# Cross attention scores with the keys on partitions, maxima and sums by short transposes and spreading products, and another prologue

## The chip, the cores and the metric

The program runs on 8 cores of one Trainium2 chip, two of the 16 batch items on each, with no exchange between them. The metric is device time of the slowest core in microseconds (us), lower is better.

## The reference

x is (16, 64, 256), the context (16, 1601, 256), with a mask on context keys. What matters, cut:

```python
def xattn(ctx, latents, mask, ...):            # 16 heads of 64
    xn, ln_lat = layer_norm(ctx, g1, b1), layer_norm(latents, g2, b2)
    q = ln_lat @ Wq
    k, v = split(concat([xn, ln_lat], axis=1) @ Wkv)      # 1601 + 64 keys
    weight = where(full_mask, (q * s) @ (k * s).T, -max)  # per head
    return (softmax(weight) @ v) @ Wout
x = x + xattn(ctx, layernorm(x), mask, ...)
x = x + causal_self_attention(layernorm(x))    # 16 heads of 16, rope
x = x + moe(layernorm(x))                      # 4 experts of 1024, top 2, gelu, constants c of the biases
```

All of it is in f32. Large products run as three products of rounded high and low parts.

## The kernel before

Each core has B = 2 batch items b of 64 latents. Wk is folded into the queries (16 heads x 64 latents = 1024 columns of 256 numbers per item, tile qkT), Wv is applied behind the attention, so keys and values are the same normalised context rows. There are 13 tiles of 128 rows (CH); the last context row, the centre, is subtracted from the others and stands outside.

The stage `prologue` loads x, weights and rows, normalises the latents, and forms the queries (L484) and, in `cross_attention`, the absorbed queries (L826, L683, L756). GpSimd takes the deviations (L304), centres rows (L341, partly on VectorE) and applies the gain (L353); ScalarE normalises (L313); TensorE transposes the rows into keyT (L794), ScalarE rounds them (L656) and VectorE writes the low part (L705).

`cross_attention` runs one list, SCHEDULE, on TensorE, ScalarE and VectorE. An entry A is a score unit: queries on partitions, 416 keys as moving columns, three products for each half of the 256 numbers (L197, in `split_pair`). VectorE adds the mask and takes the maximum of the unit (L721). When a row of 1665 is complete ScalarE exponentiates it in place with a sum (L661) and VectorE scales it (L733). T transposes four 128 x 128 blocks of prob into PSUM (L777), ScalarE rounds them into probT (L640), VectorE writes the low part (L692). V multiplies the value tile with probT, six products of 512 columns (L197 too, out `bank`, in `probT,val`). K, Q, R, N, H, S, G are keys, queries and the preparation of the next item's rows. O writes the output half to o_all (L667, L738).

`tail` has the value weights (L1074), output weights (L1085), self attention, and the experts (L1173, L1191), nearly all of it one chain. warm_up (L204) puts transposes of the identity between waits. GpSimd sums the constants of the experts in `expert_constant_sum` (L493 to L497), the last expert's and the biases (L953, L955) in the tail ahead of the second deviation (L941); L1201 spreads the sum over partitions.

The lines that set the order of the prologue's transfers are:

```python
        sp.wait_ge(lat_done, 1)
        sp.dma_start(F.lat_scratch.rearrange("b l d -> (b l) d"), lat[:, :]).then_inc(lat_out, 16)
        F.load_rows(sp, 0, 1)
...
        F.load_rows(sp, 0, 2)
        F.load_mask(sp, 0)
...
        sp.wait_ge(lat_out, 16)
        F.load_rows(sp, 0, 3)
```

## Time and profile before

| | |
|---|---|
| median of 3 runs | 275.4 us (274.71 to 276.24) |
| span of the profiled execution, slowest core | 274.3 us |
| spans of the 8 cores | 267.7 to 274.3 us |
| TensorE busy | 252.3 us, 92% |
| VectorE busy | 159.6 us, 58% |
| ScalarE busy | 112.4 us, 41% |
| GpSimd busy | 111.6 us, 41% |

PE is TensorE, PEld its weight loads, DVE VectorE, ACT ScalarE, POOL GpSimd, SP the engine that issues most transfers; SPq, POOLq are their queues. L12 is line 12 of the kernel before. The busy time of a group with several forms mixes shapes, so shapes are kept apart below. The chain of work is followed back from the last instruction, each step to what released it; "issue" is time in which nothing that the profile shows was waited for. PEclk is the granted clock as a share of 2.4 GHz.

### The profile page before, as it was taken

What the parts mean: (1) busy time and instruction counts of PE and PEld (TensorE: products, weight loads), DVE (VectorE), ACT (ScalarE), POOL (GpSimd) and SP (SyncE); (2) the same over time, 40 slices, a digit from 0 to 9 for tenths busy, and PEclk for the clock granted to TensorE, in tenths of its full rate; (3) what the DMA queues carried; (4) which work ended last, traced back from release to release, by engine and by line L of the source; (5) the groups of instructions that cost most, each with busy time, mean ns of one, the idle gap of its engine ahead of it and who ended that gap; (6) DMA issues with size and microseconds to landing.
All of it is one profiled execution on the core that took longest, in us unless ns stands there. A gap on an engine that the chain in (4) does not pass through costs nothing.

```text
span 274.3 us, 4143 instructions; the slowest of 8 cores (267.7 to 274.3 us)
## 1 busy us (share of the span) xinstructions
PE 252.3 (92%) x1547; PEld 222.6 (81%) x1547; DVE 159.6 (58%) x422; ACT 112.4 (41%) x210; POOL 111.6 (41%) x99
## 2 busy tenths in 40 slices
PE   5565799969999999999999999999999999989996
PEld 4574699859999888899989999887888758779994
DVE  1444696896999578556656487654332137535231
ACT  1245665664456854252544441543331001126330
...
GB/s 64 236 254 169 1 1 22 76 76 115 171 0 0 208 102 0 2 0 1 2 0 0 111 45 0 2 159 285 354 158 174 0 0 2 2 0 0 2 0 19
DMA packets 12683, 19.32 MB, mean 70 GB/s; under 512 B 1380, under 2 KB 10101, under 8 KB 12664
## 3 DMA queue, kind: packets, MB, share of 16 engines
...
q8 instruction: 12, 0.20, 0.3%
q14 instruction: 7, 0.06, 0.1%
...
## 4 chain that ended last, share of the span: by engine, by line
PE 80%; DMA 6%; POOL 5%; DVE 4%; issue 2%; SPq 2%; ACT 1%; POOLq 0%; DVEq 0%
PE bank L197 53%; PE bank L777 8%; DMA stage<-in_ctx 4%; PE late_bank L1173 4%; PE late_bank L1191 3%; PE sbank L1191 3%; DMA b2x<-in_b2x 2%; PE bank L794 2%; POOL cpart L496 1%; PE sbank L1173 1%; POOL cpart L493 1%; PE late_bank L1085 1%; PE sbank L1074 1%; DVE qkT L756 1%; PE bank L826 1%
## 5 line engine op out<-in xcount | busy, mean ns | idle before, releaser
L197 PE MATMUL bank<-probT,val 128*128 128x512 f32 x312 | 84.3, 407 | 0.4 <-ACT o_all L667 0.4
L197 PE MATMUL bank<-keyT,qkT 128*128 128x416 f32 x384 | 79.9, 358 | 3.4 <-DVE keyT L705 3.0
L197 PEld LDWEIGHTS bank<-keyT,qkT 128*128 128x128 f32 x384 | 72.0, 191 | 7.2 <-issue 3.2
L197 PEld LDWEIGHTS bank<-probT,val 128*128 128x128 f32 x312 | 55.0, 189 | 10.1 <-issue 0.6
L640 ACT ACTIVATE probT<-bank 128x512 fp32r<-128x512 f32 x52 | 30.9, 596 | 69.6 <-PE bank L777 69.6
L692 DVE TENSOR_TENSOR probT<-bank,probT 128x512 fp32r<-128x512 f32 x52 | 35.8, 689 | 27.8 <-ACT probT L640 27.8
L610 POOL TENSOR_TENSOR val<-stage,val 128x1024 fp32r<-128x1024 f32 (+1 forms) x8 | 15.9, 1996 | 41.8 <-ACT val L675 41.8
L721 DVE CUSTOM_DVE_ANT_0 prob_low<-bank,bias 128x416 f32<-128x416 f32 x32 | 18.8, 588 | 13.1 <-PE bank L197 12.9
L721 DVE CUSTOM_DVE_ANT_0 prob_high<-bank,bias 128x416 f32<-128x416 f32 x32 | 18.5, 586 | 7.1 <-PE bank L197 7.1
L304 POOL TENSOR_TENSOR rstd<-veps,neghalf 128x4 f32<-128x4 f32 (+2 forms) x8 | 9.1, 1143 | 28.2 <-DVE veps L292 28.2
L496 POOL TENSOR_TENSOR cpart<-cpart 128x512 f32<-128x512 f32 (+1 forms) x16 | 18.2, 1139 | 1.3
L777 PE MATMUL bank<-ident,prob_low 128*128 128x128 f32 x104 | 15.6, 272 | 2.5 <-issue 2.5
L313 ACT ACTIVATE stage<-stage,shift,rstd 128x256 f32<-128x256 f32 (+1 forms) x28 | 15.0, 603 | 5.2 <-POOL shift L305 5.2
L777 PEld LDWEIGHTS bank<-ident,prob_low 128*128 128x128 f32 x104 | 12.9, 140 | 4.8 <-issue 2.8
L493 POOL TENSOR_TENSOR cpart<-w,gb 128x1024 f32<-128x1024 f32 x8 | 15.8, 1976 | 0.5
L284 DVE BATCH_NORM_STATS2 stats<-stage 128x6 f32<-128x256 f32 x28 | 10.1, 413 | 10.1 <-DMA stage<-in_ctx 10.1
L661 ACT ACTIVATE prob_low<-prob_low,negmax 128x1665 f32<-128x1665 f32 x8 | 13.5, 1685 | 5.7 <-DVE negmax L726 5.7
L777 PE MATMUL bank<-ident,prob_high 128*128 128x128 f32 x104 | 15.5, 272 | 0.0
L661 ACT ACTIVATE prob_high<-prob_high,negmax 128x1665 f32<-128x1665 f32 x8 | 13.5, 1689 | 4.8 <-DVE negmax L726 4.8
L353 POOL TENSOR_TENSOR stage<-stage,g 128x1024 f32<-128x1024 f32 x6 | 14.4, 2419 | 2.5 <-PE bank L794 2.4
L777 PEld LDWEIGHTS bank<-ident,prob_high 128*128 128x128 f32 x104 | 12.9, 139 | 2.7
L941 POOL TENSOR_TENSOR rstd<-ve,neghalf 128x1 f32<-128x1 f32 x2 | 1.1, 554 | 34.1 <-DVE ve L968 34.1
...
## 6 DMA issues: line engine op xcount, KB each, us to landing
...
```

The source lines that it names most:

```text
L197: mm = pe.matmul(out, weights(a), moving(b), start=first and n == 0, stop=last and n == 2)
L313: act.activation(self.raw[s, c, :], self.raw[s, c, :], ACT.Identity, bias=self.shift[s, m:m + 1], scale=self.rstd[s, m:m + 1]).then_inc(se ...
L353: pool.tensor_tensor(rows, rows, self.W["g1"][:, :].unsqueeze(1).to_broadcast([P, 4, D]), ALU.mult).then_inc(self.gain_done[g], 1)
L493: link(pool.tensor_tensor(cpart[:, :, :], W["w2"][e][:, t:t + half, :], W["gb"][:, e, t:t + half].unsqueeze(2).to_broadcast([P, half, D]), ...
L496: link(pool.tensor_tensor(cpart[:, 0:n, :], cpart[:, 0:n, :], cpart[:, n:2 * n, :], ALU.add))
L610: pool.tensor_tensor(val[:, a:z, 1, :], raw[:, a:z, :], val[:, a:z, 0, :].bitcast(F32), ALU.subtract).then_inc(val_done, 1)
L640: act.activation(probT[:, n % PSPLIT, 0, :], t_bank[n % 2][:, :], ACT.Copy).then_inc(t_high, 1)
L661: act.activation(prob(i), prob(i), ACT.Exp, bias=negmax[:, i:i + 1], accum_out=psums[:, i:i + 1]).then_inc(exp_done, 1)
L692: dve.tensor_tensor(probT[:, n % PSPLIT, 1, :], t_bank[n % 2][:, :], probT[:, n % PSPLIT, 0, :].bitcast(F32), ALU.subtract).then_inc(t_don ...
L721: apart(dve.tensor_tensor_reduce(out=prob(i)[:, s], in0=s_bank[SCORE_BANK[SCORE[b, i, j]]][:, 0:QTR], in1=W["bias"][:, s], scale=1.0, scal ...
L777: mm = pe.transpose(t_bank[n % 2][:, t * P:(t + 1) * P], prob(4 * h + t)[:, c * P:(c + 1) * P], ident[:, :])
L1191: mm = pe.matmul(e_bank[e], hid[:, e, t, :], w2[e][:, t, :], start=t == 0, stop=t == HT - 1)
```

## The change

Scores are formed with the keys on partitions. There are four blocks q (item, half of the heads) of 512 columns, 13 tiles each. A tile S is again six products, now with a 128-key tile of keyT as the fixed operand and 512 query columns moving. ScalarE copies it with the mask as a bias per partition into sT; VectorE keeps a running maximum over tiles. X transposes the running maxima (four 128 x 128), VectorE reduces them and writes a diagonal, M multiplies a matrix of ones with it, so that the column's maximum stands on all partitions. D subtracts it (VectorE, 7 spans per block, in sT), E exponentiates (ScalarE), H rounds into probT (ScalarE), L subtracts for the low part (GpSimd), sum adds the tile to a running sum in a PSUM bank (VectorE). Y and R do for the sums what X and M do for the maxima; the scale is applied to the output (O) instead of the probabilities. V is as before. The transposes of prob, its scaling, and the masked custom maximum are gone. TensorE, ScalarE, VectorE and GpSimd each get a list of their own.

The mask comes as one byte per partition and tile. In the prologue g2, b2, g1, b1 and the centre row come on one partition and are spread by products with a row of ones; the latents no longer pass through DRAM; Wq comes in two halves, and the order of transfers is new. Constants of experts 0 and 2 are summed on VectorE (const), those of 1 and 3 by products in the tail in the place of most warm-ups (`constants`), and the sum is read ahead of the gates instead of behind hidden 5. The loads of three biases, b2e and x wait for the last low part and sum.

```diff
+BLOCKS = 2 * B
+TILES = BLOCKS * CH
+RING = 3
+COLS = 512
+FIRST = 2 * CH
+SCORES = [(q, c) for a, z in ((0, 4), (4, 8), (8, 13)) for q in range(2) for c in range(a, z)]
+SCORES += [(q, c) for q in range(2, BLOCKS) for c in range(CH)]
+SCORE = {t: n for n, t in enumerate(SCORES)}
+SPANS = [(0, 1), (1, 3), (3, 5), (5, 7), (7, 9), (9, 11), (11, 13)]
+SPAN_OF = [n for n, (a, z) in enumerate(SPANS) for _ in range(a, z)]
...
+ORDER = plan("""
+    Q0 Q1 K0.0.0 K0.0.1 q1 S0 Q2 S1 Q3 S2 K0.1.0 S3 K0.1.1 S4 S5 S6 S7 K0.2.0 S8 K0.2.1 S9 S10 K0.3.0 S11 S12 S13 S14 S15
+    K1.0.0 S16 K1.0.1 S17 S18 S19 K1.1.0 S20 K1.1.1 S21 S22 X0 S23 S24 M0 K1.2.0 K1.2.1 S25 K1.3.0 V0 X1 S26 V1 V2 M1 S27
+    V3 S28 V4 S29 V5 V6 S30 V7 S31 V8 S32 V9 S33 V10 Y0 V11 S34 V12 R0 S35 S36 V13 V14 S37 V15 S38 V16 S39 V17 V18 S40 X2
+    V19 S41 M2 V20 S42 V21 S43 V22 V23 Y1 S44 V24 S45 V25 R1 S46 S47 V26 V27 S48 V28 S49 V29 V30 S50 V31 S51 V32 V33 X3
+    V34 V35 M3 V36 Y2 V37 V38 R2 V39 V40 V41 V42 V43 V44 V45 V46 V47 V48 V49 Y3 V50 V51 R3
+""")
...
+SCALAR = plan("""
+    qT0 norm0.13 norm0.0 norm0.1 norm0.2 norm0.3 Q0 Q1 K0.0.0 K0.0.1 val0.0 qT1 S0 norm0.4 norm0.5 norm0.6 norm0.7 Q2 S1
...
+    K1.0.1 S17 S18 S19 K1.1.0 norm1.8 norm1.9 norm1.10 S20 K1.1.1 norm1.11 norm1.12 S21 S22 S23 S24 K1.2.0 K1.2.1 E0.0 H0
+    M0 S25 K1.3.0 E0.1 H1 H2 E0.2 H3 S26 H4 E0.3 H5 E0.4 S27 H6 E0.5 S28 H7 S29 E0.6 H8 H9 S30 H10 M1 S31 E1.0 H11 E1.1
...
+VECTOR = plan("""
+    moments0.4.0 moments0.0.0 moments0.0.1 centre0.0 moments0.1.0 Q0 K0.0.0 K0.0.1 moments0.1.1 Q1 moments0.2.0
+    moments0.2.1 moments0.3.0 S0 Q2 S1 Q3 S2 K0.1.0 centre0.3 S3 K0.1.1 S4 moments1.4.0 S5 S6 moments1.0.0 S7 K0.2.0 S8
+    moments1.0.1 K0.2.1 S9 moments1.1.0 S10 K0.3.0 moments1.1.1 S11 S12 S13 S14 moments1.2.0 S15 K1.0.0 moments1.2.1 S16
+    K1.0.1 S17 moments1.3.0 S18 S19 K1.1.0 S20 K1.1.1 centre1.3 S21 X0 S22 S23 S24 D0.0 K1.2.0 K1.2.1 D0.1 sum0 D0.2 S25
+    sum1 K1.3.0 X1 D0.3 sum2 S26 sum3 D0.4 sum4 D0.5 S27 sum5 sum6 S28 D0.6 sum7 S29 sum8 sum9 sum10 sum11 sum12 S30 D1.0
+    const0.0 const0.1 D1.1 S31 D1.2 S32 D1.3 sum13 S33 sum14 Y0 D1.4 sum15 S34 D1.5 O0 sum16 S35 sum17 sum18 S36 sum19
+    sum20 D1.6 S37 sum21 sum22 S38 sum23 sum24 sum25 S39 const0.2 const0.3 const0.4 const0.5 const0.6 const0.7 X2 S40
...
+POOL = plan("""
+    dev0.0 ck0 gain0.0 lo0.0 dev0.1 dev0.2 centre0.1 dev0.3 centre0.2 gain0.1 lo0.1 gain0.2 dev1.0 lo0.2 ck1 centre1.0
+    dev1.1 lo0.3 gain1.0 centre1.1 dev1.2 dev1.3 gain1.1 centre1.2 gain1.2 L0 L1 L2 L3 L4 L5 L6 L7 L8 L9 L10 L11 L12 L13
+    L14 L15 L16 L17 L18 L19 lo1.0 L20 L21 L22 L23 lo1.1 L24 L25 L26 L27 lo1.2 L28 lo1.3 L29 L30 L31 L32 L33 L34 L35 L36
...
         sp.dma_start(x[:, :], ins["x"]).then_inc(x_in, 16)
-        sp.dma_start(g2[:, :], ins["g2"].partition_broadcast(P)).then_inc(g2_in, 16)
-        sp.dma_start(b2[:, :], ins["b2x"].partition_broadcast(P)).then_inc(g2_in, 16)
-        F.load_centre(sp, 0)
+        sp.dma_start(pack[:, 0:4 * D], ins["pack"]).then_inc(pack_in, 16)
+        sp.dma_start(pack[:, 4 * D:5 * D], ins["ctx"][0, LAST:N, :]).then_inc(pack_in, 16)
         F.load_rows(sp, 0, 0)
-        sp.dma_start(wq[:, :, :], ins["wq"].rearrange("(k p) n -> p k n", p=P)).then_inc(wq_in, 16)
-        sp.wait_ge(lat_done, 1)
-        sp.dma_start(F.lat_scratch.rearrange("b l d -> (b l) d"), lat[:, :]).then_inc(lat_out, 16)
+        wq_rows = ins["wq"].rearrange("(k p) n -> p k n", p=P)
+        wk_rows = ins["wkT"].rearrange("(k p) n -> p k n", p=P)
+        sp.dma_start(wq[:, :, 0:INNER // 2], wq_rows[:, :, 0:INNER // 2]).then_inc(W["wq_in"][0], 16)
+        sp.dma_start(wk[:, 0:PAIRS // 2, :], wk_rows[:, 0:PAIRS // 2, :]).then_inc(W["wk_in"][0], 16)
         F.load_rows(sp, 0, 1)
-        sp.dma_start(W["g1"][:, :], ins["g1"].partition_broadcast(P)).then_inc(g1_in, 16)
-        sp.dma_start(W["g1col"][:, :], ins["g1col"]).then_inc(W["g1col_in"], 16)
-        wk_rows = ins["wkT"].rearrange("(k p) n -> p k n", p=P)
-        sp.dma_start(wk[:, 0:PAIRS // 2, :], wk_rows[:, 0:PAIRS // 2, :]).then_inc(W["wk_in"][0], 16)
         F.load_rows(sp, 0, 2)
-        F.load_mask(sp, 0)
-        sp.dma_start(W["b1x"][:, :], ins["b1x"].partition_broadcast(P)).then_inc(b1x_in, 16)
-        sp.wait_ge(lat_out, 16)
         F.load_rows(sp, 0, 3)
+        sp.dma_start(wq[:, :, INNER // 2:INNER], wq_rows[:, :, INNER // 2:INNER]).then_inc(W["wq_in"][1], 16)
         sp.dma_start(wk[:, PAIRS // 2:PAIRS, :], wk_rows[:, PAIRS // 2:PAIRS, :]).then_inc(W["wk_in"][1], 16)
...
+        pe.wait_ge(pack_in, 32)
+        row = W["ones"][0:1, :]
+        pe.matmul(gb2_bank[:, :], row, pack[:, 0:2 * D], start=True, stop=True).then_inc(gb2_full, 1)
+        pe.matmul(centre0, row, pack[:, 4 * D:5 * D], start=True, stop=True).then_inc(centre_full, 1)
+        pe.matmul(gb1_bank[:, :], row, pack[:, 2 * D:4 * D], start=True, stop=True).then_inc(gb1_full, 1)
...
+                    dve.wait_ge(maxed, SCORE[q, c - 1] + 1)
+                    dve.scalar_tensor_tensor(out=most[:, :], in0=src[:, :], scalar=mask, in1=most[:, :], op0=ALU.add, op1=ALU.max
+                                             ).then_inc(maxed, 1)
...
+                dve.tensor_tensor(sT[q % 2][:, a:z, :], sT[q % 2][:, a:z, :],
+                                  stat_bank[q % 2][:, :].unsqueeze(1).to_broadcast([P, z - a, COLS]), ALU.subtract
+                                  ).then_inc(shifted, 1)
...
+                    dve.tensor_tensor(total[:, :] if c == CH - 1 else sum_bank[:, :], sum_bank[:, :], sT[q % 2][:, c, :], ALU.add
+                                      ).then_inc(summed, 1)
...
+                    mm = split_pair(pe, out[:, :], lambda s: keyT[:, k, s, c * P:(c + 1) * P], lambda s: columns(q, k, s),
+                                    k == 0, k == KD - 1)
+                mm.then_inc(score_full, 1)
...
+            if kind == "X":
+                q, = at
+                if q == 0:
+                    pe.wait_ge(qk_low, 8)
+                upto(pe, scale_done, q - 1)
+                pe.wait_ge(maxed, SCORE[q, CH - 1] + 1)
+                for t in range(4):
+                    mm = pe.transpose(stat_bank[q % 2][:, t * P:(t + 1) * P], running[q % 2][:, t * P:(t + 1) * P], ident[:, :])
+                mm.then_inc(top_full, 1)
+            if kind == "M":
+                q, = at
+                pe.wait_ge(top_diag, q + 1)
+                pe.matmul(stat_bank[q % 2][:, :], ones[:, :], diag[:, :, :].rearrange("p t n -> p (t n)"), start=True, stop=True
+                          ).then_inc(shift_full, 1)
...
+        def constants(n):
+            if todo[0] == (TAILED[0], 0):
+                pe.wait_ge(W["gb_done"], 1)
+                pe.wait_ge(W["c_step"], 1 + 8 * (E4 - len(TAILED)))
+                pe.matmul(c_bank, ones[:, :], cacc[:, :], start=True, stop=False)
+            for e, t in todo[:n]:
+                if t == 0:
+                    pe.wait_ge(w2_in[e], 16)
+                pe.matmul(c_bank, gb[:, e, t:t + 1].to_broadcast([P, P]), w2[e][:, t, :], start=False, stop=False)
+            del todo[:n]
 
         pe.wait_ge(wt_in["wv"], 16)
         for half in range(2):
```

## Rows read from the trace of the kernel before

**Rows 1.** The page: busy time, share and instructions; shares of the chain by engine

```profile
PE 252.3 (92%) x1547; PEld 222.6 (81%) x1547; DVE 159.6 (58%) x422; ACT 112.4 (41%) x210; POOL 111.6 (41%) x99
...
PE 80%; DMA 6%; POOL 5%; DVE 4%; issue 2%; SPq 2%; ACT 1%; POOLq 0%; DVEq 0%
```

**Rows 2.** Windows: stretch, length, busy time per engine, granted clock, DMA share, GB/s

```profile
10.00:15.00 5.00, 2.35 (x13) 2.11 (x12) 1.93 (x10) 0.90 (x3) 1.03 (x1) 0.82 0.93 282
...
15.00:20.00 5.00, 4.21 (x25) 4.24 (x26) 2.70 (x11) 3.16 (x6) 0.99 (x3) 0.66 0.83 233
...
60.00:90.00 30.00, 29.23 (x162) 26.79 (x163) 26.94 (x91) 16.52 (x29) 13.62 (x12) 1.00 0.23 65
...
180.00:210.00 30.00, 29.57 (x160) 24.41 (x159) 12.85 (x19) 9.55 (x16) 6.21 (x6) 1.00 0.67 224
```

**Rows 3.** The chain in order of time, cross attention: start, us, what

```profile
29.38 3.83 PE bank L197 x12
...
35.32 2.26 PE bank L197 x12
...
58.28 2.49 issue
...
89.38 0.44 PE bank L777 x4
...
89.82 1.39 PE bank L197 x6
...
206.82 4.14 PE bank L197 x18
```

**Rows 4.** The same chain, the tail

```profile
210.96 3.64 PE sbank L1074 x64
...
214.60 1.05 PE late_bank L1080 x2
...
240.43 0.53 POOL rstd L941
...
253.68 0.43 PE sbank L1201 x2
```

**Rows 5.** Groups by line and shape: busy us, mean ns, idle before and releaser

```profile
L692 DVE TENSOR_TENSOR probT<-bank,probT 128x512 fp32r<-128x512 f32 x52 | 35.8, 689 | 27.8 <-ACT probT L640 27.8
...
L640 ACT ACTIVATE probT<-bank 128x512 fp32r<-128x512 f32 x52 | 30.9, 596 | 69.6 <-PE bank L777 69.6
...
L284 DVE BATCH_NORM_STATS2 stats<-stage 128x6 f32<-128x256 f32 x28 | 10.1, 413 | 10.1 <-DMA stage<-in_ctx 10.1
...
L705 DVE SCALAR_TENSOR_TENSOR keyT<-bank,g1col,keyT 128x512 fp32r<-128x512 f32 x12 | 8.3, 743 | 1.3 <-ACT keyT L656 1.3
...
L496 POOL TENSOR_TENSOR cpart<-cpart 128x512 f32<-128x512 f32 x8 | 10.9, 1367 | 0.6
...
L675 ACT ACTIVATE val<-stage 128x1024 fp32r<-128x1024 f32 x6 | 6.4, 1058 | 1.3 <-POOL stage L353 1.3
...
L341 DVE TENSOR_TENSOR stage<-stage 128x1024 f32<-128x1024 f32 x3 | 3.9, 1294 | 0.0
```

**Rows 6.** Timelines of PE, DVE, ACT and POOL: start, us, instruction [idle before <-releaser]

```profile
10.54 0.36 ACT L461 ACTIVATE latT<-bank 128x256 f32<-128x256 f32 x1
...
19.38 1.85 POOL L304 TENSOR_TENSOR rstd<-veps,neghalf 128x4 f32<-128x4 f32 x1 [3.93 <-DVE veps L292]
...
23.09 1.16 PE L826 MATMUL bank<-qT,wk 64*128 64x128 f32 x16 [2.14 <-DMA wk<-in_wkT]
...
24.33 1.41 DVE L284 BATCH_NORM_STATS2 stats<-stage 128x6 f32<-128x256 f32 x4 [3.97 <-DMA stage<-in_ctx]
...
26.70 1.00 POOL L304 TENSOR_TENSOR rstd<-veps,neghalf 128x4 f32<-128x4 f32 x1
...
47.82 2.38 POOL L610 TENSOR_TENSOR val<-stage,val 128x1024 fp32r<-128x1024 f32 x1
...
239.50 0.15 DVE L968 TENSOR_SCALAR ve<-mv 128x1 f32<-128x1 f32 x1
```

More of the change, by code:

```diff
@@ L167 @@
[L167 to L180 removed]
+TAILED = (1, 3)
+BLOCKS = 2 * B
+TILES = BLOCKS * CH
@@ new lines, in cross_attention @@
+    keys_done, k_full = F.keys_done, F.k_full
+    keyT, val, qkT, o_all, bias, ident, ones = (W[n] for n in ("keyT", "val", "qkT", "o_all", "bias", "ident", "ones"))
+    sT = W["sT"]
+    probT = sb("probT", [P, RING, 2, COLS], F32R)
+    x0T = sb("x0T", [P, B, KD], F32)
+    running = [sb(f"running{n}", [P, COLS], F32) for n in range(2)]
+    diag = sb("diag", [P, 4, P], F32)
+    total = sb("total", [P, COLS], F32)
+    scale = sb("scale", [P, COLS], F32)
+    seed = sb("seed", [P, COLS], F32)
@@ new lines, in _ @@
+        step = Link(dve, sem("dve_step"))
+        centre0 = bank[6][:, 0:D]
+        for kind, *at in VECTOR:
+            if kind == "moments":
+                F.moments(dve, *at, centre0)
+            if kind == "centre":
+                F.centre(dve, step, *at)
+            if kind == "const":
+                e, t = at
+                n = 1 + t + HT * [e for e in range(E4) if e not in TAILED].index(e)
+                dve.wait_ge(W["gb_done"], 1)
+                dve.wait_ge(W["w2_in"][e], 16)
+                dve.wait_ge(W["c_step"], n)
+                dve.scalar_tensor_tensor(out=W["cacc"][:, :], in0=W["w2"][e][:, t, :], scalar=W["gb"][:, e, t:t + 1],
+                                         in1=W["cacc"][:, :], op0=ALU.mult, op1=ALU.add).then_inc(W["c_step"], 1)
+            if kind == "Q":
@@ L1161, in _ @@
         mm.then_inc(S["xn2T_full"], 1)
-        warm_up(pe, W, bank[6], 4)
+        constants(1)
+        pe.matmul(c_bank, ones[0:E4, :], W["b2e"], start=False, stop=True).then_inc(S["c_full"], 1)
         pe.wait_ge(S["xn2T_done"], 1)
@@ L1287 @@
     mask = flat("mask_BxS2_bk0")
-    mask = np.concatenate([mask[:, :TAIL].reshape(B_ALL, P, CPP).transpose(0, 2, 1).reshape(B_ALL, TAIL), mask[:, TAIL:]], 1)
+    lay12 = np.ones((B_ALL, P), mask.dtype)
+    for b in range(B_ALL):
+        lay12[b, rest(b % B)] = mask[b, TAIL:LAST]
+    last = np.repeat(mask[:, LAST:], P, 1)
+    mask = np.concatenate([mask[:, :TAIL].reshape(B_ALL, P, CPP), lay12[:, :, None], last[:, :, None]], 2).astype(np.uint8)
     half = np.arange(DH // 2, dtype=np.float32)
```

846 lines of the change are left out of this document (397 added, 449 removed), and 4 rows, old and new, of the table FIRST.

## The prediction

> **What bounds the kernel now.** I read the page's busy times and the summary of its chain first: TensorE is busy 92% of the span and carries 80% of the chain that ended last, VectorE is at 58%, ScalarE and GpSimd at 41% each [rows 1]. A change that lightens TensorE shows in the time as long as none of the other three takes its place. Then the windows: from 60 to 90 us TensorE is busy 29.2 of 30 us while VectorE is at 26.9; from 180 to 210 it is 29.6 against 12.9 [rows 2]. VectorE's slack is thus not even over the stretch. Last the chain in order of time. It stands on TensorE from the first score product at 29.38 us to the last value product, which ends at 206.82 + 4.14 = 210.96 us: 181.6 us. In it six products of 512 columns take 1.39 us, six of 416 columns 2.26 / 2 = 1.13 us, a step of four transposes 0.44 us, and the longest hole is 2.49 us ahead of the first transposes [rows 3]. Work by these prices: 64 score units x 1.13 = 72.3, 52 value steps x 1.39 = 72.3, 52 transpose steps x 0.44 = 22.9, 12 key steps x 0.44 = 5.3 and two absorbed-query steps 2.2, together 175.0; so some 6.6 us of the 181.6 are holes. Ahead of it lies a prologue of 29.4 us, behind it a tail of 63.3 us.
>
> **What TensorE loses and gains.** The 52 transpose steps go: -22.9 us. 64 score units become 52 tiles of six 512-column products, 52 x 1.39 = 72.3: nothing changes. For each of the four blocks of 512 (head, query) columns come four transposes of the running maxima and four of the sums, 2 x 0.44, and two products of a ones matrix with a diagonal. Such a plain f32 product of 512 columns is nearest to the bias product at 214.60, 1.05 us [rows 4]; with a full 128-row contraction it can't be less, and the f32r price of 0.23 us does not apply. Added: 4 x (0.88 + 2.10) = 11.9 us. **Net on TensorE -11.0 us**, all of it in a stretch where the chain is TensorE.
>
> **What the others gain.** Per tile of 512 columns, with the nearest rows for each [rows 5]: VectorE takes the running maximum out of PSUM (L705, 0.74), subtracts the shift (half of L341's 1024 elements, 0.65) and adds to the running sum (L692, 0.69), 2.08 us; ScalarE copies the scores with the mask bias (L640, 0.60), exponentiates (half of L675, 0.53) and rounds (0.55), 1.7 us; GpSimd subtracts the rounded part (L496 at 512 elements, 1.37 at most; between the 256- and 1024-element rows I get 1.28). Gone are L692's 35.8 us of transposed low parts, the masked maxima of L721 and the scaling of whole rows at L733 on VectorE, and L640's 30.9 us and the row exponentials of L661 on ScalarE.
>
> Stage one, from the first score to the first broadcast of maxima (M0): TensorE has 25 scores 34.8, 10 key steps 4.4, two absorbed-query steps 2.2, X0 0.4 and M0 1.05, together 42.8 us. VectorE has in the same list 25 maxima 18.6, key low parts 6.4, query low parts 2.8, the moments of most rows of both batches 12.4 (0.41 a row tile and the small ones behind, about 0.6 together, for 21 of the 28 tiles), two small centrings 2.2, X0 1.4: 43.8. ScalarE: 25 copies 15, 23 normalisations at about 0.52 12, keys and queries 8.5, rounding of the values 3.6: about 41 with the rest. GpSimd up to its first low part: 14 passes over 1024 elements at 2.4 (as the low part at 47.82) 33.6, five deviations at 1.6 with their shift (1.00 to 1.85 [rows 6]) 8, and 4 of small ones: 46, started some 5 us before the first score. All four engines are within a few per cent of each other, in fixed orders, so here I expect holes. Two I can place. ScalarE has the rounding of values 0 (which waits for GpSimd's gain behind the first key transposes) ahead of the first score copy, and GpSimd does deviations and centring of rows 4 to 7 only after that rounding's low part; K0.1.0 then comes about 2 us late. And V0 needs M0, then D0.0 0.69, E0.0 0.6, H0 0.57 and L0 1.3, while L0 stands behind gain1.2, which waits for a key transpose placed after M0: 0.9 + 2.4 + 1.3 + semaphores = 4.7 us, of which K1.2.0, K1.2.1, S25 and K1.3.0 cover 2.7. That is a hole of 2.0 us.
>
> Stage two, from M0 to V12: TensorE 2.7 + 13 values + 9 scores + 2.0 = 35.2 us; VectorE 7 + 5 shift steps 14.1, 16 sums 11, 10 maxima 7.4, keys 2, X1 and Y0 3, constants 1: 38.7 by the means of single instructions, some 36.5 with the overlap seen in 1.41 us for four statistics of 0.41 [rows 5, 6]. VectorE is the later one by 1 to 3 us. In the two stages behind it TensorE leads again: V13 to R1 37.4 against 34, V26 to R2 29.4 against 25, and at the end 18 against 13.
>
> **Holes**: 2 for the second key group, 2 in the rest of stage one, 2 at V0, 2 in stage two, 2 later, 10 us in all against 6.6 before. Bounds: 4 (only those whose cause I can name) and 18 (the 10% that a stage of four equally loaded engines may lose, over 165 us). I take 10.
>
> **Prologue.** The DMA order changes: six broadcasts (five of 128 KB and the mask of 200 KB) and the round trip of the latents through DRAM go, and so does SP's wait for the latents, behind which the second row group, the keys' weights and the third row group were issued. The statistics of the third group waited for their rows until 24.33, and the first absorbed-query product for its weights until 23.09 [rows 6]. Without them 1.7 MB precede the first of these products; at the 233 to 282 GB/s that two windows of the prologue show [rows 2] they are there by 11 us. What is late next is the chain of small steps. b1 lands, the two tables load and latT is written at about 11 as before [rows 6]; two more f32 products of 512 columns and one of 256 stand ahead of the latents' transposes, 2.6 us at full clock and twice that at the 0.66 that was granted at 15 to 20 us [rows 2]. Query half 0 ends at 14 to 17.5, its copy 0.6, the five normalisations 2.6, centring 1.2: first keys at 18.5 to 22. Then Q and K copies on ScalarE and VectorE, with two halves of moments between them, end at 25 to 28.5. **First score at 26.5 instead of 29.4: -2.9 us**, between -5 and 0. Nearly all transfers of rows are off the path; VectorE's order puts the moments of the second group behind a centring, so the early rows are not used early.
>
> **Tail.** R3 stands behind V51 and is in the sum above. From V51's end: R3 1.05, its copy 0.6, two products with the scale at 0.69, the bias 0.69, with semaphores 3.95 us, while R3 and the first half of L1074 (3.64 / 2 [rows 4]) cover 2.9: +1.05. Two constant products (0.43 each by L1201 [rows 4]) ahead of the wait for xn: +0.86. The bias product behind xn2T instead of warm-ups: +0.4. L1201 itself leaves the path behind the first expert: -0.43. GpSimd's sums at L493 to L955 held the deviation back until 240.43 [rows 4], but VectorE's variance was ready at 239.65 anyway [rows 6], so without them only 0.7 us go. The other constant products replace warm-ups of the same length. Sum: +1.2 us. The 16 constants on VectorE, of 256 columns (0.4 to 0.5 each, by L284 of the same width [rows 5]), are in its loads above, about 7.5 us. The four bias loads and x move behind the last low part: five issues at 0.4 and 2.2 us to land are 4.4 us, against some 7 us until they are read: covered, and 1 to 2 us if a load is slow.
>
> **Sum**: 210.96 - 11.0 - 2.9 + 3.4 = 200.5 for the end of R3, + 63.3 + 1.2 = 265.0 us span of the slowest core, 9.3 less than 274.3. The median of the runs before, 275.4, is 1.1 above that span, so **I predict 266.0 us**.
>
> **Rival A, few holes**: the orders fit, 4 us of holes and a first score at 24.5: 265.0 - 6 - 2 = 257, time 258. For it: each list interleaves so that an operand is produced two tiles ahead. Against it: stage one leaves no engine any slack.
>
> **Rival B, VectorE becomes the bound.** By means of single instructions it has 43.8 + 116 = 160 us from the first score to Y3; with 6 us in which it must wait (first score, M0, last exponentials) and 3.8 for V50, V51 and R3 the stretch ends at 26.5 + 160 + 6 + 3.8 = 196.3, only 4 us ahead of TensorE's 200.5. If its instructions take 8% more, the end is 209 and the time 275: no change. For it: from 60 to 90 us VectorE is at 26.9 of 30 already. Against it: four statistics take 1.41 us where their single times sum to 1.65 [rows 5, 6]. The Trainium skill, page VectorE: DVE Perf Modes, section The DRAIN you can't avoid, says that the next instruction does not start until the pipeline is empty; by that rule the loads are the plain sums above, and the 1.41 us disagree with it in part. I give this case 270 to 277.
>
> **Rival C, slower: the running sum in place in PSUM.** No row of before shows VectorE writing PSUM, let alone reading and writing one bank in one instruction, 48 times. Its cost lies between 0.69 (a PSUM read with an SBUF write) and twice that, 1.38, if reading and writing take turns. VectorE's end of 196.3 grows by 48 for each us; the gain is gone at (274.3 - 64.5 - 196.3) / 48 = 0.28 us more, a sum of 0.97. At 1.38 the time is 196.3 + 33 + 64.5 + 1.1 = 295. I take 0.69, as every 512-element row of VectorE lies at it whether it reads PSUM or SBUF [rows 5].
>
> **Rival D, GpSimd becomes the bound.** Beside a VectorE centring with two SBUF inputs the deviation at 19.38 took 1.85 us, at 26.70 it took 1.00 [rows 6]. If that held for all of VectorE's work, low parts of 1.3 would go to 1.8, and from V32 to V51, where values come one behind another at 1.39, 20 x 0.4 = 8 us would be added: 274. Against it: the low part of values at 47.82 took 2.38, its usual time, beside VectorE work that reads PSUM, as all of the new per-tile work does. The Trainium skill, page GPSIMD Engine Reference, section Specifications, names two SBUF inputs or a two-port mode as the condition of the contention; by that rule only the constants and first sums slow GpSimd, where it has slack, and these rows agree.
>
> **How the numbers follow.** My forecast (261 to 270) 0.50; A (255 to 261) 0.20; B and D (270 to 277) 0.20; C or another doubled step (over 277) 0.10. The range 257 to 275 leaves out about 0.06 below and 0.14 above. A measurement can tell about 0.5%, 274.0 to 276.8, from no change: faster 0.83, same 0.06, slower 0.11.
>
> **What would show it.** Right: the chain on TensorE from about 26.5 to 200, VectorE at 75 to 85% of that stretch with the sum at 0.69 us, holes near K0.1.0 and V0 of 2 us each, TensorE's products with the diagonals at 1.05. Wrong: sums or shifts well above 0.7 per tile, VectorE in the chain for tens of us, a granted clock below 1.00 behind 60 us, a first score outside 24 to 29, or a hole of several us between V51 and the second half of L1074.

## The result, and the profile after

The changed kernel takes 283.9 us (median of 4 runs, 283.5 to 284.2) against 275.7 us for the kernel before on the same chip: a ratio of 1.033, 95% interval 1.029 to 1.037. It is slower by 8 us, where 266.0 us was predicted. Its profiled execution has a span of 282.4 us on the slowest core.

The page of the changed kernel: busy times, then shares of the chain that ended last.

```profile
PE 252.7 (90%) x1288; PEld 196.1 (69%) x1288; DVE 198.4 (70%) x344; ACT 151.8 (54%) x259; POOL 125.3 (44%) x103
...
PE 57%; DVE 15%; issue 12%; ACT 7%; POOL 6%; DMA 2%; DVEq 0%; POOLq 0%; ACTq 0%; SPq 0%
```

TensorE's share of the chain fell from 80% [rows 1] to 57%, VectorE's rose from 4% to 15%. VectorE's busy time rose by 39 us. The groups of the new work, by line and shape (busy us, mean ns, idle before), answer [rows 5]:

```profile
L678 DVE SCALAR_TENSOR_TENSOR running<-bank,bias,running 128x512 f32<-128x512 f32 x48 | 35.8, 745 | 7.4 <-ACT sT_high L582 3.9 <-ACT sT_low L582 3.0
...
L542 POOL TENSOR_TENSOR probT<-sT_low,probT 128x512 fp32r<-128x512 f32 x26 | 34.1, 1314 | 24.8 <-ACT probT L603 24.3
...
L717 DVE TENSOR_TENSOR bank<-bank,sT_high 128x512 f32<-128x512 f32 x22 | 15.3, 694 | 1.4
...
L699 DVE TENSOR_TENSOR sT_low<-sT_low,bank 128x1024 f32<-128x1024 f32 x12 | 14.4, 1208 | 0.7 <-issue 0.7
L642 DVE SCALAR_TENSOR_TENSOR cacc<-w,gb,cacc 128x256 f32<-128x256 f32 x16 | 14.2, 888 | 1.5
...
L220 DVE TENSOR_SCALAR negmean<-mv 128x4 f32<-128x4 f32 x4 | 2.5, 624 | 0.1
```

The first four lie where they were expected, at 0.745, 1.31, 0.69 and 0.60 us a tile. The last two don't: 256 columns of a constant take 0.89 us, more than 512 columns of a maximum, and a negation of four numbers per partition takes 0.62.

TensorE's timeline (start, us, instruction, idle before it and what ended that), the first score, the largest holes and the tail:

```profile
26.01 1.63 PE L123 MATMUL bank<-qkT,keyT 128*128 128x512 f32 x6 [2.92 <-DVE qkT L649]
...
42.67 6.96 PE L123 MATMUL bank<-qkT,keyT 128*128 128x512 f32 x18 [5.25 <-DVE running L678]
...
90.70 1.64 PE L123 MATMUL bank<-probT,val 128*128 128x512 f32 x6 [1.48 <-issue]
...
149.15 1.13 PE L808 MATMUL bank<-diag,ones 128*128 128x512 f32 x2 [3.03 <-DVE diag L688]
...
219.32 1.97 PE L1074 MATMUL late_bank<-o_all,wv 128*64 128x128 f32 x32 [1.10 <-ACT o_all L616]
```

Behind the hole of 5.25 us, 18 products take 6.96 us; in e_all (below), where the clock was granted in full, they take 4.38. The windows (stretch, busy time per engine, granted clock, DMA share, GB/s) say why, and show two more such places, behind the hole of 3.03 us and in the tail; the whole tail had 1.00 before:

```profile
34.00:42.00 8.00, 3.42 (x16) 2.21 (x14) 6.68 (x7) 5.49 (x10) 4.85 (x2) 0.96 0.00 0
42.00:46.00 4.00, 3.33 (x8) 2.65 (x9) 1.93 (x3) 0.68 (x2) 2.38 (x1) 0.50 0.74 65
46.00:50.00 4.00, 3.63 (x12) 2.54 (x10) 0.90 (x3) 1.34 (x3) 0.00 (x0) 0.72 0.86 190
...
148.00:156.00 8.00, 6.85 (x21) 5.17 (x22) 7.43 (x12) 3.05 (x5) 1.53 (x1) 0.79 0.00 0
...
244.00:248.00 4.00, 4.00 (x16) 3.11 (x15) 1.03 (x4) 0.38 (x1) 0.00 (x0) 0.73 0.00 0
```

TensorE idled for more than half of 34 to 42 us, and from 42 to 46 its clock was granted at the lower level, 1.2 GHz.

Cut into stages and set against the prediction, whose sum was 265.0 us (46.8 is the 42.8 us of stage one with its two holes of 2; 127.2 is what is left of 200.5, the predicted end of R3; the columns are in us):

| stage of the profiled execution | predicted | measured | |
|---|---|---|---|
| start to first score | 26.5 | 26.0 | -0.5 |
| stage one, to the end of M0 | 46.8 | 59.7 | +12.9 |
| end of M0 to the end of R3 | 127.2 | 130.6 | +3.4 |
| tail | 64.5 | 66.1 | +1.6 |

Three quarters of the miss of 17.4 us lie in stage one. The hole at 42.67 us ends with VectorE. Its timeline there, GpSimd's and ScalarE's:

```profile
36.95 2.07 DVE L265 TENSOR_TENSOR stage<-stage 64x256 f32<-64x256 f32 x1 [1.25 <-ACT stage L243]
39.05 2.45 DVE L266 TENSOR_TENSOR stage<-stage,g1b 64x256 f32<-64x256 f32 x1
41.53 0.42 DVE L267 TENSOR_TENSOR stage<-lat,xn 64x256 f32<-64x256 f32 x1
```

```profile
36.37 2.37 POOL L261 TENSOR_TENSOR stage<-stage 128x1024 f32<-128x1024 f32 x1 [2.44 <-ACT stage L243]
38.70 2.52 POOL L274 TENSOR_TENSOR stage<-stage,g1b 128x1024 f32<-128x1024 f32 x1
42.39 2.38 POOL L536 TENSOR_TENSOR val<-stage,val 128x1024 fp32r<-128x1024 f32 x1 [1.17 <-ACT val L625]
```

```profile
41.25 1.06 ACT L625 ACTIVATE val<-stage 128x1024 fp32r<-128x1024 f32 x1 [2.46 <-POOL stage L274]
```

Three steps of the same 64x256 shape, all with two inputs in SBUF: the first ends at 39.02 and the second at 41.50 us, 0.3 us behind the end of GpSimd's instruction beside it (38.74 and 41.22); the third, beside nothing, takes 0.42. At the same time ScalarE stands for GpSimd's gain (L274) ahead of the rounding val0.1, with the copies of scores 5 to 7 behind it. Right behind, VectorE stands once more, for item 1's centre row, whose load waits until the shared tile is free:

```profile
49.06 0.43 DVE L213 BATCH_NORM_STATS2 stats<-stage 128x6 f32<-128x256 f32 x1 [5.13 <-DMA stage<-in_ctx]
```

And the six constants in a row ahead of the hole of 3.03 us, on VectorE, take 1.2 us each:

```profile
140.48 7.23 DVE L642 SCALAR_TENSOR_TENSOR cacc<-w,gb,cacc 128x256 f32<-128x256 f32 x6
```

**Theory 1**: VectorE stands at placed causes (the steps with two SBUF inputs, the shared centre tile, the constants), and TensorE waits behind it. **Theory 2**: four engines with equal loads in fixed orders lose this time anyway, and whichever cause is removed the next takes its place.

### The profile page after: what moved, and what is told of

Same layout as the page of the kernel before. It is cut to its first block, busy times and chain, and to the rows that moved or that the text cites. A ratio compares the mean times of both kernels' runs of the same rounds, so it can differ in the third digit from the quotient of the medians.

```text
span 282.4 us, 3768 instructions; the slowest of 8 cores (276.5 to 282.4 us)
## 1 busy us (share of the span) xinstructions
PE 252.7 (90%) x1288; PEld 196.1 (69%) x1288; DVE 198.4 (70%) x344; ACT 151.8 (54%) x259; POOL 125.3 (44%) x103
## 4 chain that ended last, share of the span: by engine, by line
PE 57%; DVE 15%; issue 12%; ACT 7%; POOL 6%; DMA 2%; DVEq 0%; POOLq 0%; ACTq 0%; SPq 0%
PE bank L123 33%; PE late_bank L1175 4%; DVE running L678 3%; ACT stage L243 3%; PE bank L130 3%; DMA stage<-in_ctx 2%; PE late_bank L1193 2%; PE sbank L1193 2%; DVE cacc L642 2%; DVE bank L717 2%; POOL val L536 2%; DVE stage L265 2%; PE sbank L1175 1%; PE late_bank L1085 1%; POOL rstd L233 1%
## 5 line engine op out<-in xcount | busy, mean ns | idle before, releaser
L123 PE MATMUL bank<-qkT,keyT 128*128 128x512 f32 x312 | 85.7, 417 | 12.0 <-DVE running L678 9.1
L123 PEld LDWEIGHTS bank<-qkT,keyT 128*128 128x128 f32 x312 | 59.6, 196 | 30.1 <-DVE running L678 11.9
L542 POOL TENSOR_TENSOR probT<-sT_low,probT 128x512 fp32r<-128x512 f32 x26 | 34.1, 1314 | 24.8 <-ACT probT L603 24.3
L542 POOL TENSOR_TENSOR probT<-sT_high,probT 128x512 fp32r<-128x512 f32 x26 | 34.2, 1330 | 21.2 <-ACT probT L603 21.2
L678 DVE SCALAR_TENSOR_TENSOR running<-bank,bias,running 128x512 f32<-128x512 f32 x48 | 35.8, 745 | 7.4 <-ACT sT_high L582 3.9
L582 ACT ACTIVATE sT_high<-bank,bias 128x512 f32<-128x512 f32 x26 | 17.8, 684 | 15.8 <-PE bank L123 15.8
L274 POOL TENSOR_TENSOR stage<-stage,g1b 128x1024 f32<-128x1024 f32 x6 | 14.5, 2413 | 21.3 <-PE bank L775 21.3
L582 ACT ACTIVATE sT_low<-bank,bias 128x512 f32<-128x512 f32 x26 | 17.7, 681 | 11.2 <-PE bank L123 11.2
L603 ACT ACTIVATE probT<-sT_high 128x512 fp32r<-128x512 f32 x26 | 16.2, 627 | 12.9 <-PE bank L123 12.8
L603 ACT ACTIVATE probT<-sT_low 128x512 fp32r<-128x512 f32 x26 | 16.3, 629 | 10.9 <-PE bank L123 10.6
L536 POOL TENSOR_TENSOR val<-stage,val 128x1024 fp32r<-128x1024 f32 (+1 forms) x8 | 15.9, 1985 | 3.9 <-ACT val L625 3.9
L699 DVE TENSOR_TENSOR sT_low<-sT_low,bank 128x1024 f32<-128x1024 f32 (+1 forms) x14 | 15.8, 1132 | 0.7 <-issue 0.7
L642 DVE SCALAR_TENSOR_TENSOR cacc<-w,gb,cacc 128x256 f32<-128x256 f32 x16 | 14.2, 888 | 1.5
```

The lines of the kernel that those rows point to most:

```text
L123: mm = pe.matmul(out, weights(a), moving(b), start=first and n == 0, stop=last and n == 2)
L274: pool.tensor_tensor(rows, rows, self.W["g1"].unsqueeze(1).to_broadcast([P, 4, D]), ALU.mult).then_inc(self.gain_done[g], 1)
L536: pool.tensor_tensor(val[:, a:z, 1, :], raw[:, a:z, :], val[:, a:z, 0, :].bitcast(F32), ALU.subtract).then_inc(val_done, 1)
L542: pool.tensor_tensor(probT[:, v % RING, 1, :], sT[q % 2][:, c, :], probT[:, v % RING, 0, :].bitcast(F32), ALU.subtract).then_inc(low_done, 1)
L582: act.activation(sT[q % 2][:, c, :], ring_bank((kind, n))[:, :], ACT.Identity, bias=bias[:, q // 2, c:c + 1]).then_inc(copied, 1)
L603: act.activation(probT[:, v % RING, 0, :], sT[q % 2][:, c, :], ACT.Copy).then_inc(high_done, 1)
```

## The experiments

All were timed beside the kernel before on the same chip, in three batches (medians of before 274.2, 275.4 and 274.6 us, and 273.9 for the last run; 275.7 for the changed kernel above). Ratios are to that, with 95% intervals. A difference in us between runs of different batches carries the shift of these medians with it, up to 1.8 us; the ratios do not. Stages and holes are those of the one profiled execution.

### Single causes out of the changed kernel

**e_centre**, the centre row of item 1 in a tile of its own, loaded at once:

```diff
-        for g in range(4):
-            sp.wait_ge(self.keys_done[g], b)
-        sp.wait_ge(self.xn0_done, b)
-        sp.dma_start(self.raw[:, 13, :], ...)
+        sp.dma_start(self.raw[:, 13 + b, :], ...)
```

> The changed kernel, but the centre row of item 1 has a tile of its own and is loaded at once, not behind the keys of item 0. Theory 1 (places): in the changed kernel VectorE stood 5.1 us in front of this row (its transfer was issued at 42.11 and landed at 49.06), with the next maxima behind it in the queue, so TensorE's score ring was empty. That wait goes: 279 to 280 us against 283.9, and the moments of item 1 start at about 44. Theory 2 (load: four engines equally full, holes appear wherever one is filled): the time stays within 1 us of 283.9, as the same work only moves.

Measured: 281.6 us, 1.026 (1.018 to 1.034), between the two expectations; the interval overlaps that of the changed kernel. VectorE's stand of 5.13 us is gone, the hole ahead of it stayed at 5.26, and stage one is only 0.5 us shorter (59.2): the stand lay beside the 18 products at the lower clock, which take 7.20 us here, so TensorE had waited only 0.81 for it. Another 1.2 us of the profiled span (280.3) are the tail, which had no lowered clock here. TensorE's timeline:

```profile
43.15 7.20 PE L123 MATMUL bank<-qkT,keyT 128*128 128x512 f32 x18 [5.26 <-DVE running L676]
```

**e_pool**, both small centrings on GpSimd, behind its centring of the same item's third group:

```diff
-K0.1.0 centre0.3 S3          (VectorE; centre1.3 likewise)
+K0.1.0 S3
-centre0.2 gain0.1            (GpSimd)
+centre0.2 centre0.3 gain0.1
```

> The changed kernel, but the three small centring steps of the 64 last rows (each item) run on GpSimd instead of VectorE. Theory 1 (places, contention): on VectorE two of them took 2.07 and 2.45 us instead of 0.4, ending with GpSimd's own instruction each time, and TensorE stood for 5.25 us. On GpSimd they take 0.73 each. But the load of the centre row still waits for them and is issued no earlier than about 41 us, so VectorE now reaches that row sooner and waits longer for it: 282 to 284 us alone, and the gain shows only together with the early centre row. Theory 2 (load): VectorE loses 7.4 us of busy time, which gives 3 to 5 us back by itself: 279 to 281.

Measured: 283.5 us, 1.035 (1.029 to 1.040). The hole of 5.25 fell to 1.06 us, and one of 4.98 stands 9 us later: VectorE stood 6.72 us for the centre row's load. Alone, this edit is worth nothing that can be told from noise. TensorE's timeline:

```profile
48.47 1.11 PE L780 MATMUL bank<-ident,stage 128*128 128x128 f32 x4 [4.98 <-DVE running L683]
```

**e_noconst**, the 16 constant steps (L642) left out, so the output lacks the constants of experts 0 and 2:

```diff
-sum25 S39 const0.2 const0.3 const0.4 const0.5 const0.6 const0.7 X2 S40 const2.0 const2.1 const2.2 S41 D2.0
+sum25 S39 X2 S40 S41 D2.0          (VectorE; the other seven likewise)
```

> The changed kernel without the 16 sums of constants of experts 0 and 2 on VectorE (these constants are left out of the output). Theory 1 (contention): each took 0.89 us in the mean where 0.4 to 0.5 was counted, because it reads two operands from SBUF beside GpSimd; six of them in a row (7.2 us) made the maxima of block 2 late, TensorE stood 3.0 us ahead of M2 and ran the next 12 products at the lower clock for another 2 us. Expected 278.5 to 280 us. Theory 2 (load): 14.2 us less on an engine that is the bound from 90 to 160 us would give 7 to 10 us: 274 to 277.

Measured: 277.2 us, 1.012 (1.007 to 1.018), between the two expectations: 6.7 us less than the changed kernel, 2.0% or some 5.7 us by the ratios. The end of M0 to the end of R3 took 125.0 us instead of 130.6, less than the 127.2 predicted; the 3.03 us hole ahead of M2 is gone, and with it the lower clock behind. The tail is 1.1 us shorter, at a clock of 1.00. M2 in TensorE's timeline, with no hole ahead of it:

```profile
144.82 1.02 PE L808 MATMUL bank<-diag,ones 128*128 128x512 f32 x2
```

**e_both**, the edits of e_centre and e_pool together:

> The early centre row and the small centring steps on GpSimd together. Theory 1: both holes of the first stage go, 5.2 + 5.1 us, and with them the lower clock from 42 to 50 us (another 2.7 us): 271 to 274 us, M0 ends at about 74 instead of 85.7. Theory 2: the two single effects add up without more, 278 to 280 us.

Measured: 279.7 us, 1.022 (1.013 to 1.030). This is theory 2's number, and theory 1's 271 to 274 was missed, but the trace names a cause. ScalarE's timeline, then GpSimd's and TensorE's:

```profile
43.73 1.06 ACT L628 ACTIVATE val<-stage 128x1024 fp32r<-128x1024 f32 x1 [4.95 <-POOL stage L272]
```

```profile
38.87 0.74 POOL L263 TENSOR_TENSOR stage<-stage 64x256 f32<-64x256 f32 x1
39.69 0.74 POOL L264 TENSOR_TENSOR stage<-stage,g1b 64x256 f32<-64x256 f32 x1
40.51 0.73 POOL L265 TENSOR_TENSOR stage<-lat,xn 64x256 f32<-64x256 f32 x1
41.31 2.38 POOL L272 TENSOR_TENSOR stage<-stage,g1b 128x1024 f32<-128x1024 f32 x1
```

```profile
46.20 1.12 PE L778 MATMUL bank<-ident,stage 128*128 128x128 f32 x4 [3.36 <-DVE running L681]
```

ScalarE stands 4.95 us at the rounding val0.1, which waits for gain0.1, now later by the 2.3 us of small centrings. The copies of scores 5 to 7 stand behind val0.1 in its list, VectorE's maxima behind the copies, TensorE behind VectorE.

### Is it the length of GpSimd's instruction?

**e_split**, the changed kernel with each centring and gain as two instructions of half the size:

```diff
-        pool.tensor_tensor(rows, rows, g1 ... [P, 4, D], ALU.mult)
+        for n in range(2):
+            rows = self.raw[:, 4 * g + 2 * n:4 * g + 2 * n + 2, :]
+            mm = pool.tensor_tensor(rows, rows, g1 ... [P, 2, D], ALU.mult)
```

> The changed kernel, with each centring and gain of 128x1024 issued as two instructions of 128x512, GpSimd's work otherwise the same. Theory 1: a VectorE instruction with two SBUF inputs stands until the GpSimd instruction that is running has ended; with halves the 64x256 centring steps (2.07 and 2.45 us) take at most 1.3 us each and the 64x256 group is done 1.5 to 2.5 us earlier. Theory 2: the two share a port for as long as GpSimd works, whatever the length of its instructions: the steps stay above 2 us. The span moves little by either, -2 to +1 us (281 to 285), since item 1's centre row still makes VectorE stand.

VectorE's and GpSimd's timelines at the same place:

```profile
37.62 0.99 DVE L267 TENSOR_TENSOR stage<-stage 64x256 f32<-64x256 f32 x1 [1.26 <-ACT stage L243]
38.64 1.37 DVE L268 TENSOR_TENSOR stage<-stage,g1b 64x256 f32<-64x256 f32 x1
40.05 1.37 DVE L269 TENSOR_TENSOR stage<-lat,xn 64x256 f32<-64x256 f32 x1
```

```profile
37.04 2.69 POOL L262 TENSOR_TENSOR stage<-stage 128x512 f32<-128x512 f32 x2 [2.92 <-ACT stage L243]
39.70 2.85 POOL L276 TENSOR_TENSOR stage<-stage,g1b 128x512 f32<-128x512 f32 x2
```

The first two VectorE steps now take 0.99 and 1.37 us beside GpSimd instructions of about 1.4, where they took 2.07 and 2.45 beside 2.4 and 2.5; the third, which had stood beside nothing, now has a neighbour and takes 1.37 as well. Neighbour halved, wait halved: the step waits for the end of one GpSimd instruction. The time is 280.3 us, 1.019 (1.012 to 1.026), 3.6 less; I had expected at most 2. Not all of it is the shorter waits: in the profiled execution (280.4 us) stage one is 1.3 us shorter (58.4, its hole 4.05 us), the tail 1.1, at a clock of 1.00, and the stretch between them 0.8 longer. The Trainium skill, page SBUF — State Buffer, section Who interferes with whom, states this as a rule: the port pair that the two engines share is an exclusive lock, whoever issues first has it for the whole instruction, and the other blocks fully. These rows agree with it.

### Repairs together

**e_late** (to e_both): the 16 constants moved to where GpSimd and TensorE don't meet them, six between Y3 and O3, six behind O3, four in the tail behind the copy of y:

```diff
-Y3 O3
+Y3 const0.0 ... const0.5 O3 const0.6 const0.7 const2.0 const2.1 const2.2 const2.3      (VectorE)
```

> Against the run with both small centrings on GpSimd and item 1's centre row in a tile of its own (279.7 us): the 16 constant steps of VectorE moved out of stage two and three, 6 to behind Y3, 6 behind O3, 4 into the tail, where GpSimd has no work. Theory 1 (they cost because they stand in VectorE's list where TensorE waits for it, and because each waits for GpSimd's running instruction): the 3 us hole ahead of the third block's broadcast goes, the mean of one step falls from 0.89 to about 0.45 us, time 274 to 276. Theory 2 (other work fills what they leave): no more than 2 us, 278 to 280.

Measured: 275.1 us, 1.000 (0.997 to 1.004), 2.1% less than e_both by the ratios, as theory 1 had it. The same instruction, by line:

```profile
L645 DVE SCALAR_TENSOR_TENSOR cacc<-w,gb,cacc 128x256 f32<-128x256 f32 x12 | 5.8, 483 | 1.7 <-DVE cacc L645 0.5
```

0.48 us instead of 0.89: of the 14.2 us that the 16 constants took, 6.5 are gone where GpSimd is idle beside them.

**e_val** (to e_both): only two places in the lists:

```diff
-S4 val0.1 S5 S6 S7 K0.2.0        (ScalarE)
+S4 S5 S6 S7 val0.1 K0.2.0
-centre0.2 centre0.3 gain0.1      (GpSimd)
+centre0.2 gain0.1 centre0.3
```

> Against the same run (279.7 us): in the first stage the rounding of values 4 to 7 stands behind the copy of score 7 in ScalarE's list instead of behind that of score 4, and GpSimd does the small centring of the first item behind the gain of rows 4 to 7. Theory 1 (four score copies stand behind a rounding that waits for GpSimd's gain): ScalarE's stand of 4.95 us and TensorE's hole of 3.36 at 46 us go, and the clock is not lowered there, time 275 to 277. Theory 2 (the engines are equally loaded and the next wait takes its place): 278 to 280.

Measured: 276.9 us, 1.006 (1.002 to 1.011), as theory 1 had it; stage one 52.2 us instead of 55.3, ScalarE's stand and the hole of 3.36 are gone.

**e_all**, e_late and e_val together, with gain1.2 behind L3 in GpSimd's list:

```diff
-centre1.2 centre1.3 gain1.2 L0 L1 L2 L3 L4        (GpSimd)
+centre1.2 centre1.3 L0 L1 L2 L3 gain1.2 L4
```

> All repairs in one: centre row of item 1 in its own tile, small centrings on GpSimd, the two orders of the first stage, the gain of item 1's rows 8 to 11 behind GpSimd's fourth low part (so that the first value products don't wait for it) and the 16 constants behind the last sums. Nothing that the change computes is left out. If the terms are additive (4.9 for the constants, 4 for the first stage, 1.5 for the first values): 268 to 271, faster than the kernel before. If each removal only shows the next hole: 274 to 277.

Measured: **270.4 us, 0.983 (0.978 to 0.989)**: faster than the kernel before by 1.7% and than the changed one by 4.8%. The page:

```profile
PE 246.6 (92%) x1288; PEld 193.3 (72%) x1288; DVE 185.7 (69%) x338; ACT 151.6 (57%) x259; POOL 129.3 (48%) x109
...
PE 71%; issue 11%; DVE 8%; ACT 5%; POOL 4%; POOLq 0%; DVEq 0%; ACTq 0%
```

Its stages in the table's order: 25.6, 52.2, 124.8 and 65.7 us. Against e_late the stretch behind M0 is 2.6 us shorter: with TensorE's holes equal (2.8 us in both), e_late had the lower clock behind V0, e_all 1.00 from M0 to R3. Whether the moved gain1.2 did that is not shown: e_both had nearly e_late's holes there (1.94 and 0.90 us against 1.95 and 0.83) and kept 1.00. The windows, e_late and then e_both:

```profile
86.00:90.00 4.00, 3.17 (x12) 2.40 (x13) 3.72 (x7) 3.79 (x5) 2.11 (x2) 0.67 0.95 231
90.00:100.00 10.00, 10.00 (x35) 7.61 (x34) 9.05 (x11) 4.84 (x7) 4.24 (x4) 0.79 0.30 97
```

```profile
86.00:90.00 4.00, 2.92 (x14) 2.21 (x15) 4.00 (x7) 3.65 (x5) 1.99 (x3) 1.00 0.79 193
90.00:94.00 4.00, 4.00 (x19) 3.08 (x17) 3.96 (x6) 2.54 (x5) 3.36 (x3) 1.00 0.99 323
```

**e_cback**, e_all with both small centrings back on VectorE, in the places that the change gives them:

```diff
+K0.1.0 centre0.3 S3   ...   K1.1.1 centre1.3 S21        (VectorE)
-centre0.3   ...   -centre1.3                            (GpSimd)
```

> The run with all repairs (270.4 us) with one thing put back: both small centrings (three steps of 64x256 per item, two SBUF inputs each) on VectorE again, where the change has them. Theory 1 (each stands until GpSimd's running instruction has ended, and TensorE waits behind them): each group takes 4 to 5 us instead of 1.3, the hole of about 5 us near 43 us is back, time 273 to 276. Theory 2 (their cost was only that they stood in an order that was late anyway, as moving them alone gained nothing): 270 to 271.5.

Measured: 278.3 us, 1.014 (1.009 to 1.018), 8.0 more than e_all, 3.1% by the ratios. TensorE's timeline, e_cback and then e_all:

```profile
42.86 7.08 PE L123 MATMUL bank<-qkT,keyT 128*128 128x512 f32 x18 [5.26 <-DVE running L676]
```

```profile
39.01 4.38 PE L123 MATMUL bank<-qkT,keyT 128*128 128x512 f32 x18 [1.07 <-DVE running L682]
```

The hole is 4.2 us longer, the three scores behind it take 2.7 more at the lower clock, and a hole of 1.47 us stands ahead of the last score before M0, where e_all has none: 8.4 in all, against which e_all has its own stretch of lower clock at 26 to 34 us (0.79 granted, 1.00 in e_cback). Stage one took 59.8 against 52.2. The edit that alone gained nothing measurable is worth 8.0 once the order behind it is mended, more than the 2.6 to 5.6 us that theory 1 had expected. At their own 0.42 us the three steps ahead of the hole would take 1.3; they took 4.94, as in the changed kernel.

### What was left

**e_stats**, e_all with the negated mean and variance plus epsilon on GpSimd:

```diff
-            dve.tensor_scalar(self.negmean[:, cols], self.mv[:, cols, 0], -1.0, None, ALU.mult)
+        link(pool.tensor_tensor(self.negmean[:, cols], self.mv[:, cols, 0], self.consts[:, 0, cols], ALU.mult))
```

> The run with all repairs (270.4 us), with the negated mean and variance plus epsilon of each row group computed on GpSimd (two steps of about 0.2 us more per group, 8 groups) instead of by VectorE's tensor_scalar steps, of which the first takes up to 1.64 us where GpSimd is at work (sum 4.8 us for eight). Theory 1 (that wait is on the path: the hole of 1.61 us at 65 us ends with it): 268 to 269.5. Theory 2 (GpSimd is the late engine of stage one, and the deviation comes 0.4 us later): 270.5 to 272.

Measured: 270.9 us, 0.986 (0.982 to 0.990), no gain. The hole of 1.61 us at 65 us is gone, one of 2.36 stands at 54. Here theory 2 holds: what VectorE gave up, GpSimd had to take, and stage one is no shorter (53.0 us against 52.2).

**e_fin**, e_stats with O3 ahead of the 12 constants that stand behind Y3:

```diff
-Y3 const0.0 ... const0.5 O3 const0.6
+Y3 O3 const0.0 ... const0.5 const0.6        (VectorE)
```

> As the run before this one, and the last block's scaling O3 ahead of all constants in VectorE's list (in the run with all repairs six constants stood ahead of it and TensorE's hole before the second half of the wv products was 1.78 us instead of 1.10). Expected 0.7 us less than that run, 267.5 to 271. If the statistics on GpSimd cost time, the two cancel and it stays at 270 to 271.

Measured: 272.4 us, 0.994 (0.991 to 0.996), 1.6 more instead of 0.7 less. TensorE's timeline:

```profile
207.14 1.97 PE L1084 MATMUL late_bank<-o_all,wv 128*64 128x128 f32 x32 [1.10 <-ACT o_all L622]
...
214.01 1.99 PE L1095 MATMUL late_bank<-wout,y 128*128 128x256 f32 x8 [1.93 <-DVE y L956]
```

The hole at wv fell from 1.78 to 1.10 as meant; between O3 and VectorE's copy of y there are now twelve constants instead of six (7.3 us), and a hole of 1.93 us opened. The tail is 1.4 us longer (67.2).

**e_last**, e_all with GpSimd's row steps in halves and the constants placed three, seven and six around O3 and the copy of y:

```diff
-Y3 const0.0 ... const0.5 O3 const0.6 ... const2.3
+Y3 const0.0 const0.1 const0.2 O3 const0.3 ... const2.1        (VectorE)
```

> The run with all repairs (270.4 us), with two edits in different places: each centring and gain of 128x1024 on GpSimd as two of 128x512, and of the 16 constants three ahead of O3, seven between O3 and the copy of y, six behind that copy. Theory 1: the first negated mean of the third row group of item 1 (1.64 us) and so the hole of 1.61 at 65 us get up to 1.2 us shorter, the hole ahead of the second half of the wv products is 1.1 instead of 1.78, the hole of 1.93 ahead of the second half of wout stays away: 268.5 to 269.7. Theory 2 (GpSimd's longer total, some 0.15 us per group, and the other engines' orders use it up): 270 to 271.

Measured: 269.7 us, 0.986 (0.983 to 0.990). VectorE's timeline at the negation, e_last and then e_all:

```profile
62.81 0.54 DVE L217 TENSOR_SCALAR negmean<-mv 128x4 f32<-128x4 f32 x1
```

```profile
62.62 1.64 DVE L217 TENSOR_SCALAR negmean<-mv 128x4 f32<-128x4 f32 x1
```

The hole behind it is 0.53 us instead of 1.61, that at wv 1.10, none opened at wout; stage one took 51.3 us; the tail took 0.4 more, with the lower clock in it (0.79 granted at 226 to 234 us). The median is 0.7 us below e_all's, but the ratio is not lower, and the two ratios' intervals overlap: the same time.

## Why the prediction was wrong

**What held.** The first score (26.0, predicted 26.5), by the steps named: latT at 10.6 us, the first half of the queries at 15.9, the first keys at 20.2. Six products 1.4 us, the sum in place in PSUM 0.69 (rival C falls), the maxima 0.745, the shift 0.60 a tile, GpSimd's low part 1.31 to 1.33. The spreading product, which by the prediction couldn't be under 1.05 us, took 0.86, a copy of 512 columns on ScalarE 0.68 instead of 0.60. V0 began 5.0 us behind M0's end, predicted 4.7. The hole of 1.05 us ahead of the second half of wv measured 1.10. With the constants out of it, at full clock, the stretch behind M0 took 124.8 to 125.0 us against 127.2; without its 2.7 to 2.9 us of holes that is 122, and the predicted work is 121.2. So the 11 us net on TensorE are there: the gain that was predicted exists and was taken back elsewhere.

**The step that failed** is the load of stage one with its 4 us of holes, 46.8 us; it took 59.7. Of the 12.9 us over, 6.8 are holes (10.8 instead of 4), 3.6 the clock (0.94 granted over the stage), and 2.5 TensorE time that I had not counted. Its VectorE sum counted "two small centrings 2.2"; they took 8.2 us (4.5, 2.9 and 0.8 by line), 4.9 of them in one stretch ahead of three scores. The holes that I placed were not the large ones: at the second key group 0.3 us instead of 2. What stood in their place were three waits that I had not followed through the fixed orders: VectorE's maxima behind the small centring, then behind the load of item 1's centre row, and ScalarE's score copies behind val0.1, which waited for gain0.1. Undoing the first alone gained nothing, because the other two were as late (holes of 4.98 us in e_pool, 3.36 in e_both); all three together gave 7.4 us in this stage (59.7 to 52.2). The 52.2 that stay are 5.4 over the prediction: 5.3 us of holes instead of 4, a granted clock of 0.97 over the stage (1.6 us), and the same 2.5 us that I had not counted. That much of theory 2 is right: none of the twelve experiments got stage one below 51.3 us.

**The second term** was the constants: "about 7.5 us" of VectorE time in stretches where I gave it slack. They took 14.2, six of them in a row ahead of X2, so that M2 came 3.03 us late and 1.7 us were lost at the lower clock behind it (0.79 granted over 8 us). Without them the 130.6 us behind M0 are 5.6 fewer.

**Why both were mis-sized.** Rival D had the contention and its condition, and the wrong victim. It read the 1.85 us of one GpSimd deviation [rows 6] as GpSimd being slowed, and concluded that the constants cost little, since GpSimd has slack there. The lock stops whichever comes second, for the length of the other's instruction; GpSimd's are long (1.3 to 2.4 us) and followed one another where these VectorE steps stood, so it was VectorE, at its short ones, that paid. In the row that I read, VectorE's centring had started first, at 19.14 us, and so GpSimd paid. A price of 0.42 us was a price beside an idle GpSimd. What the prediction named as signs of being wrong came in two places: VectorE has 15% of the chain, some 42 us, and the granted clock fell below 1.00 behind 60 us (0.79 at 148 to 156).

**The tail** was 1.6 us over 64.5. In the four runs whose granted clock stayed at 1.00 there, with O3 as in the change, it is 65.0. The other 1.1 us are the window at 240 to 248 us, where short constant products and waits take turns. It came in some runs of the same tail and not in others, and what decides that is open.

**The range** reached to 275 because holes were bounded at 18 us, which gives 274; 10% of the 165 us named would be 16.5. Over the work that I had summed, the stretch lost 16.9 us in stage one and 9.4 behind it (130.6 less the 121.2 of work in the 127.2). A bound in per cent was an opinion about orders; following val0.1's operands back through three lists would have shown that the waits were there. Small slips in the working changed nothing: a clock of 0.66 makes a time 1.5 times as long and not twice, and five issues at 0.4 and 2.2 us are 4.2 and not 4.4. The section of the Trainium skill that rival B draws on (page VectorE: DVE Perf Modes, section The DRAIN you can't avoid) goes on that an instruction that isn't held starts earlier. The 1.41 us of four statistics agree with that.
